# Reciprocal roots by logarithm and exponential on ScalarE, more idle products in the head, and a new order of first loads

## The chip, the cores and the metric

The kernel runs on the 8 cores of one Trainium2 chip, as two dies of four cores. Each core has its own engines (TensorE for products, VectorE, ScalarE, GpSimd, SyncE for issuing DMAs) and does its own share of the images; no core waits for another. The metric is the device time of one execution in microseconds (us), which is that of the slowest core. Median before: 135.97 us of 3 runs (135.74 to 136.36).

## The reference, cut to what matters

32 images of 224x224 are cut into 28x28 patches of 8x8, embedded to 64 features, 32 text tokens of each image are appended (816 tokens), then one attention layer and one layer of experts follow, each behind a normalisation and with a residual.

```python
h = einsum('bnk,dk->bnd', patches(x), W) + b          # 784 tokens of 64
h = concatenate([h, txt], axis=1)                     # 816 tokens
h = h + attn(layernorm(h))                            # softmax over 816 keys, 64 features
h = h + ffn(layernorm(h))                             # router, top 2 of 6 experts, 3 layers each

def layernorm(x): return (x - mean(x)) / sqrt(var(x) + 1e-5)
```

All arithmetic is in float32. The reciprocal root of the variance is needed for each token, twice.

## The kernel before

A core has 4 images. An image's 816 tokens stand in rows of 102 partitions by 8 groups of 64 features (`h1`), in 4 double tiles. Image 0 is normalised in two halves (`PARTS`), the others whole.

The way of image 0 through the head, with the lines of its operations: `embed` (855) multiplies patches by the embedding weights on TensorE; VectorE adds the token bias (`add_bias`, 1587), sums the features (`total1`, 1593) and subtracts the mean (`subtract1`, 1614); ScalarE squares (1312); VectorE sums the squares (`variance1`, 1626); GpSimd raises the variance to the power -0.5 (`root1`, 669); VectorE multiplies (`norm1`, 504); TensorE turns the rows into columns (`norm1_turned`, 866); ScalarE copies them to `x1` (1340). Query and key weights are first multiplied together: `prepare_turned` (816), `turned_copy` on ScalarE (1275), `prepare_score` (823), `score_high`. Then come `query` (877), `query_copy` (1350), and the seven `scores` (890), of each of which VectorE takes the row maxima (1649). `diagonal` on GpSimd (659) lays the maxima out, and `shift` (904) adds them to the query product in two halves, h = 0 and 1. From there `scores_t` (913) makes the scores again, turned and shifted, ScalarE exponentiates them (`exps`, 1374), and `attend` (935) sums them up with the keys. The second normalisation is made of the same steps with GpSimd's root (`root2`), and the experts follow (1018, 1032, 1053).

The order of the work is written out by hand for every engine, as a list of calls at the end of its block; an engine takes its queue in order. `BANK_USES` gives the order in which TensorE fills the 8 PSUM banks and which bank each product uses; a product waits until the former holder of its bank has been read.

`wake(0, n)` (809) is one idle product: 128x128 zeros against 512 columns of bfloat16 zeros, into bank 7. It reads nothing that is loaded, and nobody reads it. Five of them (805) run ahead of everything on TensorE, six more stand in the head.

Loads: SyncE issues the patches of image 0 in two parts, then query, patches 1, first, patches 2 and 3, late, other (551 to 559); ScalarE's queue issues embed_w, early (bias and identity in one pack of 128 KB) and text (1268 to 1270). VectorE waits for early and eps ahead of everything but its first memset; GpSimd waits for early before `fold` (744), TensorE before the first `norm1_turned`. ScalarE's table of functions is loaded by the compiler, ahead of the first activation (1459). SyncE stores and reloads the key rows through memory, and later the expert shares.

```python
def root(b, k, p=0):                                  # GpSimd, before
    pool.wait_ge(var_ready[k][b], p + 1)
    values, into = (tokens_of(x[k][:, b, :], b, k, p) for x in (var, rstd))
    pool.tensor_tensor(into, values, tokens_of(minus_half[:, :], b, k, p), ALU.pow
                       ).then_inc(rstd_ready[k][b], 1)
```

## Time and profile before

| | |
|---|---|
| median of 3 runs | 135.97 us |
| the profiled execution's own time | 135.9 us |
| its span (first to last instruction, slowest core, 2) | 133.9 us |
| spans of the 8 cores | 129.5 to 133.9 us |
| TensorE busy | 126.4 us (94%), 807 products |
| VectorE, ScalarE, GpSimd busy | 85.8, 63.7, 43.0 us |
| GpSimd, reciprocal roots (line 669) | 13.9 us in 9 |

A profile shows one execution. Times are from the first instruction of the core named. An entry of the timeline gives start, duration, engine, line, operation, what it writes and reads, how many of them, and in brackets how long the engine stood idle before it and what released it. The ends of products are modelled, so a busy TensorE need not be at its peak. PEclk is the granted share of TensorE's clock in a stretch: 1.00 is 2.4 GHz, 0.50 is 1.2 GHz, and a value between is a mean of the two.

### The profile page before, as it was taken

The page shows a single profiled execution, that of the slowest core. Times are in us where ns is not written, and L with a number is a line of the kernel's source. Part 1 is how long each engine was busy: PE and PEld are TensorE (multiplying, and loading weights), DVE is VectorE, ACT ScalarE, POOL GpSimd, SP SyncE. Part 2 cuts the span into 40 slices and gives each one's busy share as a digit, 9 for nine tenths or more (in the row PEclk, how much of TensorE's full clock was granted, in tenths as well). Part 3 has the DMA queues.
Part 4 walks back from the last instruction along what each step waited for, and adds up shares of the span by engine and source line. Part 5 has one row for each costly group of instructions (what it writes and reads, how often), then busy time and mean ns, then how long its engine had stood idle before and what let it go on. Part 6 is the DMA issues. An engine that isn't in the chain of part 4 may idle for free.

```text
span 133.9 us, 2388 instructions; the slowest of 8 cores (129.5 to 133.9 us)
## 1 busy us (share of the span) xinstructions
PE 126.4 (94%) x807; PEld 63.1 (47%) x807; DVE 85.8 (64%) x177; ACT 63.7 (48%) x125; POOL 43.0 (32%) x63
## 2 busy tenths in 40 slices
PE   6998999999999999899999999999999999999980
PEld 1665465534333445345446336444546554443640
DVE  0366175724894874788602958688987978865760
ACT  3132611258714667796302768645596435615110
POOL 6055261891299524304510354183004000000000
PEclk9999999999999999999999999999999999999999
DMA  4891310120002301240000000006359803940015
GB/s 114 170 279 23 71 39 0 21 47 0 0 0 54 77 2 39 58 99 6 0 0 0 5 0 0 0 6 174 87 130 233 171 0 88 235 130 0 5 31 156
DMA packets 10876, 8.53 MB, mean 64 GB/s; under 512 B 7868, under 2 KB 9161, under 8 KB 10860
## 3 DMA queue, kind: packets, MB, share of 16 engines
q1 hardware_dynamic: 10568, 8.15, 25.0%
q10 hardware_dynamic: 296, 0.23, 0.9%
q8 instruction: 7, 0.11, 0.3%
q14 instruction: 5, 0.04, 0.1%
HBM read 6.54 MB, written 1.73 MB: 62 GB/s over the span
## 4 chain that ended last, share of the span: by engine, by line
PE 89%; DVE 3%; DMA 2%; ACT 2%; issue 1%
PE work L913 15%; PE work L935 14%; PE work L890 7%; PE work L1032 7%; PE work L1018 6%; PE work L855 6%; PE work L1053 5%; PE work L877 3%; PE work L953 3%; PE work L940 2%; DMA patches<-in_patches 2%; PE work L921 2%; PE work L866 2%; PE work L1066 2%; PE work L809 2%; PE work L1005 2%
## 5 line engine op out<-in xcount | busy, mean ns | idle before, releaser
L1649 DVE TENSOR_REDUCE minus_max<-work 128x1 f32<-128x816 f32 (+1 forms) x28 | 27.7, 1005 | 16.8 <-PE work L890 16.6
L913 PE MATMUL work<-shifted,x 64*128 64x408 f32 x96 | 24.0, 574 | 0.8 <-DVE xc L1663 0.4
L1374 ACT ACTIVATE probs<-work 128x816 f32<-128x816 f32 x24 | 20.3, 848 | 7.2 <-PE work L913 6.9
L669 POOL TENSOR_TENSOR rstd<-var,minus_half 102x8 f32<-102x8 f32 (+1 forms) x9 | 13.9, 1542 | 27.4 <-DVE var L1626 24.4
L935 PE MATMUL work<-probs,keys 128*64 128x408 f32 x96 | 20.3, 518 | 0.0
L890 PE MATMUL work<-x_hi,query_hi 64*128 64x408 f32 x56 | 15.1, 522 | 0.7 <-DVE minus_max L1649 0.3
L1778 DVE SCALAR_TENSOR_TENSOR scaled<-work,minus_b,spread 128x816 f32<-128x816 f32 x12 | 12.7, 1064 | 3.5 <-PE work L1032 2.7
L913 PEld LDWEIGHTS work<-shifted,x 64*128 64x128 f32 x96 | 8.3, 195 | 8.2 <-issue 5.8
L890 PEld LDWEIGHTS work<-x_hi,query_hi 64*128 64x128 f32 x56 | 6.5, 210 | 11.8 <-issue 11.5
L1455 ACT ACTIVATE act<-work 128x816 f32<-128x816 f32 x12 | 10.0, 854 | 4.0 <-PE work L1018 3.9
L1032 PE MATMUL work<-act,late 64*64 64x408 f32 x48 | 10.7, 510 | 0.0
L1032 PE MATMUL work<-act,other 64*64 64x408 f32 x48 | 10.4, 511 | 0.0
L1018 PE MATMUL work<-x,expert_w 64*64 64x408 f32 x96 | 9.7, 504 | 0.0
L935 PEld LDWEIGHTS work<-probs,keys 128*64 128x64 f32 x96 | 6.0, 136 | 7.3 <-issue 6.8
L855 PE MATMUL work<-embed_w,patches 128*98 128x128 f32 x32 | 8.1, 433 | 0.2 <-DMA patches<-in_patches 0.2
L1053 PE MATMUL work<-scaled,late 64*64 64x408 f32 x72 | 8.2, 503 | 0.0
L855 PEld LDWEIGHTS work<-embed_w,patches 128*98 128x98 f32 x32 | 6.9, 282 | 2.1 <-DMA embed_w<-in_embed 1.1
L1312 ACT ACTIVATE sq<-xc 102x512 f32<-102x512 f32 (+1 forms) x9 | 5.2, 582 | 5.2 <-DVE xc L1614 4.9
L659 POOL TENSOR_TENSOR max_diag<-fold,minus_max 128x320 fp32r<-128x320 f32 (+1 forms) x6 | 3.4, 561 | 12.5 <-PE work L890 10.3
L531 POOL TENSOR_TENSOR h<-xc,h 102x512 f32<-102x512 f32 x3 | 3.8, 1267 | 10.4 <-DVE xc L1663 10.4
L1626 DVE TENSOR_REDUCE var<-sq 102x8 f32<-102x520 f32 (+1 forms) x9 | 5.7, 632 | 2.1 <-ACT sq L1312 2.1
L1593 DVE TENSOR_REDUCE total<-h 102x8 f32<-102x512 f32 (+1 forms) x9 | 5.6, 621 | 1.4 <-POOL h L531 1.1
(136 smaller groups left out, 184.7 us busy)
## 6 DMA issues: line engine op xcount, KB each, us to landing
spread<-share_rows SPq DMA_DIRECT2D x18, 204.0 KB, 4.4
key_rows<-lifted_rows SPq DMA_DIRECT2D x8, 102.0 KB
keys<-key_rows SPq DMA_DIRECT2D x8, 96.0 KB
out<-h SPq DMA_DIRECT2D x3, 192.0 KB
late<-in_late SPq DMA_DIRECT2D x1, 409.5 KB, 7.4
patches<-in_patches SPq DMA_DIRECT2D x1, 392.0 KB, 6.2
last_keys<-key_rows SPq DMA_DIRECT2D x16, 6.0 KB
patches<-in_patches SPq DMA_DIRECT2D x2, 98.0 KB, 3.1
```

The lines of the kernel that those rows point to most:

```text
L669: pool.tensor_tensor(into, values, tokens_of(minus_half[:, :], b, k, p), ALU.pow).then_inc(rstd_ready[k][b], 1)
L855: mm = pe.matmul(bank(u)[0:SEEN, i * P:(i + 1) * P], patches[:, b, t * SEEN:(t + 1) * SEEN], embed_w[:, :], start=True, stop=True)
L890: mm = pe.matmul(bank(u, h)[:, 0:HALF], query_hi[rows, b % 2, t * P:(t + 1) * P], x1_hi[rows, b % 2, :], start=True, stop=True)
L913: mm = pe.matmul(bank(u, r)[:, 0:HALF], x1[rows, b % RING, k * P:(k + 1) * P], side(shifted[rows, b % 2, :], h), start=True, stop=True)
L935: mm = pe.matmul(part(u)[rows], keys[:, b % RING, t, :], side(probs[:, b % 2, t, :], h), start=(t == 0), stop=False)
L1018: mm = pe.matmul(bank(u, h)[HALVES[j ^ h], 0:HALF], expert_w[rows, e * D:(e + 1) * D], x2[rows, b % RING, :], start=True, stop=True)
L1032: mm = pe.matmul(bank(u, h)[HALVES[j], 0:HALF], (other_w2 if h else w2)[rows, q, HALVES[j]], act1[rows, b % 2, q, h, :], start=True, stop= ...
L1053: mm = pe.matmul(bank(u, j)[HALVES[h], 0:HALF], w3[rows, q, :], scaled[rows, q, h, :], start=(q == 0), stop=(q == PAIRS - 1))
L1374: act.activation(probs[:, b % 2, 2 * k:2 * k + 2, h * HALF:(h + 1) * HALF], pair(u), ACT.Exp, scale=SCALE).then_inc(read[u.bank], 1)
L1455: act.activation(act1[:, b % 2, q, :, :], pair(u), ACT.Relu).then_inc(read[u.bank], 1)
L1649: dve.tensor_reduce(minus_max[0:n, b, t:t + 1], pair(u)[0:n], AX.XY, ALU.max, negate=True).then_inc(read[u.bank], 1)
L1778: dve.scalar_tensor_tensor(out=scaled[:, q, :, :], in0=pair(u), scalar=minus_b2[:, q:q + 1], in1=spread[:, b % 2, q, :, :], op0=ALU.max, o ...
```

## The change

Roots. GpSimd's power is dropped; ScalarE does each root as an Ln and an Exp with scale -0.5, on one table set that is loaded by a call at the head of its list. Idle products: 22 behind the first five instead of 6. Loads: the pack early is loaded as two DMAs, the bias ahead of the text, the identity behind it, and SyncE waits for the text before its later issues. The maxima of image 0 are laid out in four pieces instead of three. The lists of all engines and the banks are written anew.

```diff
-MAX_TILES = [(range(0, 4), range(4, 6), range(6, NT))] + ...
+MAX_TILES = [(range(0, 3), range(3, 4), range(4, 6), range(6, NT))] + ...
...
@@ SyncE
                 sp.dma_start(patches[:, 0, cols], patches_in[0][:, cols]).then_inc(patches0_loaded[p], 16)
+            sp.wait_ge(text_loaded, 16)
             sp.dma_start(query_pack[:, :], query_in).then_inc(query_loaded, 16)
...
@@ GpSimd
-            pool.wait_ge(early_loaded, 16)
+            pool.wait_ge(ident_loaded, 16)
+            pool.wait_ge(bias_loaded, 16)
             pool.tensor_tensor(fold[:, :], ident[:, 0:D], ident[:, D:P], ALU.add).then_inc(fold_made, 1)
             pool.wait_ge(fold_made, 1)
 
-            root1(0, 0)
-            root1(0, 1)
             lift(0)
             subtract1(1, 0)
-            root1(1, 0)
+            add_bias(2, 0)
+            diagonal(0, 0)
+            diagonal(0, 1)
             norm1(1, 0)
...
@@ TensorE
             def norm1_turned(b, p):
                 if b == 0:
-                    pe.wait_ge(early_loaded, 16)
+                    pe.wait_ge(ident_loaded, 16)
...
+            wake(0, 0)
+            wake(0, 1)
+            wake(0, 2)
+            wake(0, 3)
             embed(0, 0)
             embed(0, 1)
-            wake(0, 0)
+            wake(0, 4)
+            wake(0, 5)
+            wake(0, 6)
+            wake(0, 7)
+            wake(0, 8)
+            wake(0, 9)
+            wake(0, 10)
+            wake(0, 11)
+            wake(0, 12)
             prepare_turned(0)
-            wake(0, 1)
+            wake(0, 13)
+            embed(1, 0)
+            wake(0, 14)
+            wake(0, 15)
+            norm1_turned(0, 0)
             prepare_score(0)
-            wake(0, 2)
-            embed(1, 0)
-            norm1_turned(0, 0)
-            wake(0, 3)
             norm1_turned(0, 1)
+            prepare_first(0)
+            wake(0, 16)
             query(0)
-            prepare_first(0)
-            wake(0, 4)
+            wake(0, 17)
+            wake(0, 18)
+            wake(0, 19)
             scores(0, 0)
             embed(2, 0)
             scores(0, 1)
...
             scores(0, 4)
-            wake(0, 5)
+            wake(0, 20)
+            wake(0, 21)
             scores(0, 5)
-            norm1_turned(1, 0)
             shift(0, 0)
             scores(0, 6)
+            norm1_turned(1, 0)
             scores_t(0, 0)
+            scores_t(0, 1)
             query(1)
-            scores_t(0, 1)
             shift(0, 1)
             scores_t(0, 2)
...
@@ ScalarE
             act.dma_start(embed_w[:, :], embed_in).then_inc(embed_loaded, 16)
-            act.dma_start(early[:, :], early_in).then_inc(early_loaded, 16)
+            bias_columns = columns(EARLY, "token_bias")
+            act.dma_start(token_bias[0:SEEN], early_in[0:SEEN, bias_columns]).then_inc(bias_loaded, 16)
             act.dma_start(h1[SEEN:ROWS, :, :], text_in).then_inc(text_loaded, 16)
+            act.dma_start(ident, early_in[:, columns(EARLY, "ident")]).then_inc(ident_loaded, 16)
...
+            def root(b, k, p=0):
+
+                act.wait_ge(var_ready[k][b], p + 1)
+                values, into = (tokens_of(x[k][:, b, :], b, k, p) for x in (var, rstd))
+                act.activation(into, values, ACT.Ln).then_inc(logs_made[k][b % 2], 1)
+                act.wait_ge(logs_made[k][b % 2], b // 2 * len(PARTS[b % 2] if k == 1 else WHOLE[b]) + p + 1)
+                act.activation(into, into, ACT.Exp, scale=-0.5).then_inc(rstd_ready[k][b], 1)
...
+            act.preload_act_table_set("natural_log_exp_and_others")
             act.wait_ge(warm_made, 1)
             act.activation(warm[:, :], warm[:, :], ACT.Exp)
 
             square1(0, 0)
+            square1(0, 1)
             turned_copy(0)
-            square1(0, 1)
+            root1(0, 0)
+            root1(0, 1)
             copy1(0, 0)
+            copy1(0, 1)
             score_high(0)
-            copy1(0, 1)
             query_copy(0)
             square1(1, 0)
             first_high(0)
             embed_copy(2, 0)
+            root1(1, 0)
             embed_copy(3, 0)
...
@@ VectorE
             dve.memset(idle_w[:, :], 0.0).then_inc(awake, 1)
-            dve.wait_ge(early_loaded, 16)
+            dve.wait_ge(bias_loaded, 16)
             dve.wait_ge(eps_made, 2)
 
             add_bias(0, 0)
-            add_bias(0, 1)
             total1(0, 0)
             subtract1(0, 0)
+            add_bias(0, 1)
             total1(0, 1)
+            subtract1(0, 1)
             variance1(0, 0)
-            subtract1(0, 1)
             variance1(0, 1)
...
             scale_pair(3, 2)
+            sum_moe(2)
             moe_copy(3, 1)
-            sum_moe(2)
             add_moe(3, 0)
+            add_moe(2, 0)
             add_moe(3, 1)
-            add_moe(2, 0)
```

The second normalisation's roots move in the same way: root2(0) to root2(3) leave GpSimd's list and stand on ScalarE behind square2 of their image, or, for images 1 to 3, a few operations behind it.

## Rows read from the trace of the kernel before

**Rows 1.** Spans and mean granted clock of the cores, three of eight

```profile
core 2: 133.9 us, clock 0.998
core 3: 129.5 us, clock 0.965
...
core 5: 129.7 us, clock 0.995
```

**Rows 2.** Busy time by stretch: cores 0, 5, 3 and 2, one line each

```profile
18.00:21.00 3.00, 2.90 (x13) 1.89 (x12) 2.01 (x3) 0.60 (x1) 2.71 (x2) 0.50 0.03 6
...
18.00:21.00 3.00, 2.58 (x15) 1.54 (x15) 2.90 (x4) 0.60 (x1) 2.55 (x3) 1.00 0.15 33
...
21.00:24.00 3.00, 2.78 (x11) 1.35 (x10) 1.87 (x3) 1.06 (x2) 2.85 (x6) 0.59 0.27 61
...
80.00:100.00 20.00, 20.00 (x162) 10.09 (x164) 16.58 (x53) 12.89 (x29) 6.26 (x6) 1.00 0.24 60
```

The columns of rows 2 are the stretch, its length, the busy time (and instructions) of TensorE's products, its weight loads, VectorE, ScalarE and GpSimd, the granted clock, the DMA share and GB/s.

**Rows 3.** Timeline of core 2, TensorE's products in the head

```profile
1.20 2.31 PE L805 MATMUL work<-idle_w 128*128 128x512 bf16 x5 [1.20 <-DVE idle_w L1803]
...
3.71 2.13 PE L855 MATMUL work<-embed_w,patches 128*98 128x128 f32 x8 [0.20 <-DMA patches<-in_patches]
...
12.59 1.73 PE L877 MATMUL work<-x,score_w 64*128 64x408 f32 x4 [0.52 <-ACT x L1340]
...
15.41 0.71 PE L890 MATMUL work<-x_hi,query_hi 64*128 64x408 f32 x2
...
30.32 0.68 PE L904 MATMUL work<-max_diag,all_ones 128*128 128x408 f32 x1
```

**Rows 4.** Timeline of core 5, the same products and the first maximum

```profile
13.27 0.95 PE L877 MATMUL work<-x,score_w 64*128 64x408 f32 x4 [0.52 <-ACT x L1340]
...
15.32 0.45 PE L890 MATMUL work<-x_hi,query_hi 64*128 64x408 f32 x2 [0.48 <-issue]
...
15.81 1.01 DVE L1649 TENSOR_REDUCE minus_max<-work 128x1 f32<-128x816 f32 x1 [2.18 <-PE work L890]
...
25.67 0.45 PE L904 MATMUL work<-max_diag,all_ones 128*128 128x408 f32 x1
```

**Rows 5.** Timeline of core 3, first scores and second shift

```profile
14.19 0.45 PE L890 MATMUL work<-x_hi,query_hi 64*128 64x408 f32 x2 [0.48 <-issue]
...
25.55 0.45 PE L904 MATMUL work<-max_diag,all_ones 128*128 128x408 f32 x1
```

**Rows 6.** Timeline of core 2, VectorE, ScalarE and GpSimd in image 0's first normalisation

```profile
4.99 0.42 DVE L1587 TENSOR_TENSOR h<-work,early 98x256 f32<-98x256 f32 x1 [3.85 <-PE work L855]
...
7.44 0.36 ACT L1275 ACTIVATE turned_w<-work 64x256 f32<-64x256 f32 x1
...
8.13 2.40 POOL L669 TENSOR_TENSOR rstd<-var,minus_half 102x4 f32<-102x4 f32 x2 [3.28 <-DVE var L1626]
```

**Rows 7.** Timelines of cores 5 (three rows) and 4 (the last), waits in the head

```profile
5.20 0.43 DVE L1587 TENSOR_TENSOR h<-work,early 98x256 f32<-98x256 f32 x1 [4.06 <-DMA early<-in_early]
...
7.14 0.72 PEld L816 LDWEIGHTS work<-query_pack 65*64 65x64 f32 x4 [0.62 <-DMA query_pack<-in_query]
...
11.52 0.42 DVE L504 TENSOR_TENSOR xn<-xc,rstd 102x256 f32<-102x256 f32 x1 [0.91 <-POOL rstd L669]
...
6.40 0.42 DVE L1593 TENSOR_REDUCE total<-h 102x4 f32<-102x256 f32 x1 [0.49 <-DMA h<-in_text]
```

**Rows 8.** Groups of instructions, core 2: count, busy us, mean ns, idle before them

```profile
L1649 DVE TENSOR_REDUCE minus_max<-work 128x1 f32<-128x816 f32 (+1 forms) x28 | 27.7, 1005 | 16.8 <-PE work L890 16.6
...
L669 POOL TENSOR_TENSOR rstd<-var,minus_half 102x8 f32<-102x8 f32 (+1 forms) x9 | 13.9, 1542 | 27.4 <-DVE var L1626 24.4 <-PE work L913 2.9
...
L1459 ACT ACT_TABLE_LOAD x1 | 1.3, 1283 | 2.3 <-issue 2.3
...
L1413 ACT ACTIVATE gap_exp<-gap 102x8 f32<-102x8 f32 x4 | 0.9, 214 | 0.9 <-DVE gap L1717 0.9
```

**Rows 9.** DMA issues, core 2: KB each, median us to landing

```profile
early<-in_early ACTq DMA_DIRECT2D x1, 128.0 KB, 3.2
```

More of the change, by code:

```diff
@@ new lines @@
+    (0, ("wake", 16), 7, 1),
+    (0, ("query",), 0, 2),
+    (0, ("wake", 17), 7, 1),
+    (0, ("wake", 18), 7, 1),
+    (0, ("wake", 19), 7, 1),
+    (0, ("scores", 0), 2, 2),
+    (2, ("embed", 0), 5, 1),
+    (0, ("scores", 1), 2, 2),
+    (0, ("scores", 2), 4, 2),
+    (3, ("embed", 0), 6, 1),
+    (0, ("scores", 3), 2, 2),
+    (0, ("scores", 4), 4, 2),
+    (0, ("wake", 20), 7, 1),
+    (0, ("wake", 21), 7, 1),
+    (0, ("scores", 5), 2, 2),
+    (0, ("shift", 0), 0, 1),
+    (0, ("scores", 6), 4, 2),
@@ L123 @@
+    (1, ("norm1", 0), 0, 1),
+    (0, ("scores_t", 0), 2, 2),
+    (0, ("scores_t", 1), 4, 2),
+    (1, ("query",), 2, 2),
+    (0, ("shift", 1), 1, 1),
+    (0, ("scores_t", 2), 4, 2),
+    (1, ("scores", 0), 6, 2),
+    (0, ("scores_t", 3), 0, 2),
+    (1, ("scores", 1), 4, 2),
     (0, ("scores_t", 4), 6, 2),
-    (1, ("scores", 1), 0, 2),
+    (1, ("scores", 2), 0, 2),
     (0, ("scores_t", 5), 4, 2),
-    (1, ("scores", 2), 6, 2),
+    (1, ("scores", 3), 6, 2),
     (0, ("blend",), 0, 1),
-    (1, ("scores", 3), 4, 2),
@@ L153 @@
-    (2, ("shift", 1), 5, 1),
-    (2, ("scores_t", 0), 2, 2),
+    (0, ("attn",), 4, 2),
+    (1, ("scores_t", 2), 2, 2),
+    (2, ("shift", 0), 6, 1),
+    (3, ("scores", 0), 4, 2),
+    (2, ("shift", 1), 7, 1),
+    (1, ("scores_t", 3), 2, 2),
+    (2, ("scores_t", 0), 6, 2),
     (3, ("scores", 1), 4, 2),
+    (2, ("scores_t", 1), 2, 2),
     (1, ("scores_t", 4), 6, 2),
-    (2, ("scores_t", 1), 2, 2),
     (3, ("scores", 2), 4, 2),
+    (2, ("scores_t", 2), 2, 2),
     (1, ("scores_t", 5), 6, 2),
-    (2, ("scores_t", 2), 2, 2),
@@ L179 @@
     (2, ("scores_t", 6), 0, 1),
[L180 to L192 removed]
+    (3, ("scores_t", 2), 2, 2),
+    (2, ("attn",), 4, 2),
+    (0, ("bias",), 7, 1),
@@ L193 @@
+    (1, ("norm2",), 6, 1),
+    (3, ("scores_t", 3), 0, 2),
+    (3, ("scores_t", 4), 2, 2),
+    (0, ("weights",), 4, 1),
+    (3, ("blend",), 5, 1),
+    (1, ("router",), 7, 1),
+    (1, ("logits",), 0, 1),
+    (3, ("scores_t", 5), 2, 2),
+    (3, ("scores_t", 6), 4, 1),
+    (2, ("norm2",), 6, 1),
     (2, ("router",), 7, 1),
-    (2, ("logits",), 1, 1),
-    (0, ("expert_w",), 2, 1),
-    (3, ("attn",), 4, 2),
+    (2, ("logits",), 0, 1),
     (1, ("weights",), 6, 1),
+    (0, ("expert_w",), 7, 1),
@@ L211 @@
-    (1, ("hidden2", 1), 2, 2),
-    (3, ("norm2",), 5, 1),
-    (0, ("back",), 0, 2),
-    (3, ("router",), 2, 1),
-    (3, ("logits",), 7, 1),
-    (2, ("weights",), 6, 1),
-    (1, ("hidden2", 2), 4, 2),
-    (1, ("moe",), 2, 2),
+    (0, ("hidden1", 2), 6, 2),
+    (0, ("hidden2", 1), 4, 2),
+    (2, ("hidden1", 0), 0, 2),
+    (0, ("moe",), 2, 2),
+    (0, ("hidden2", 2), 6, 2),
+    (1, ("hidden2", 0), 0, 2),
+    (1, ("hidden1", 2), 4, 2),
+    (2, ("hidden1", 1), 6, 2),
+    (3, ("norm2",), 4, 1),
@@ L228 @@
-    (3, ("spread", 0), 2, 2),
-    (3, ("spread", 1), 0, 2),
-    (3, ("spread", 2), 6, 2),
-    (2, ("hidden2", 2), 2, 2),
-    (3, ("hidden2", 0), 0, 2),
-    (3, ("hidden2", 1), 6, 2),
-    (3, ("hidden2", 2), 2, 2),
+    (2, ("hidden2", 0), 0, 2),
+    (3, ("hidden1", 2), 2, 2),
+    (1, ("back",), 6, 2),
+    (3, ("weights",), 5, 1),
+    (2, ("hidden2", 1), 2, 2),
+    (3, ("hidden2", 0), 0, 2),
+    (3, ("spread", 0), 4, 2),
+    (3, ("spread", 1), 6, 2),
+    (3, ("spread", 2), 2, 2),
+    (2, ("hidden2", 2), 4, 2),
@@ L235 @@
+    (2, ("moe",), 6, 2),
+    (3, ("hidden2", 1), 2, 2),
+    (3, ("hidden2", 2), 4, 2),
     (3, ("moe",), 0, 2),
-    (3, ("back",), 6, 2),
-    (2, ("back",), 2, 2),
+    (3, ("back",), 2, 2),
+    (2, ("back",), 4, 2),
 )
@@ L398, in encoder_kernel @@
         last_cut = sem("last_cut")
+        logs_made = {k: [sem(f"logs_made{k}_{b}") for b in range(2)] for k in (1, 2)}
         warm_made = sem("warm_made")
@@ L1142, in _ @@
             scores(2, 5)
+            query(3)
+            scores(2, 6)
+            attn(0)
             scores_t(1, 2)
-            scores(2, 6)
-            scores_t(1, 3)
-            query(3)
-            attn(0)
             shift(2, 0)
```

370 lines of the change are left out of this document (171 added, 199 removed).

## The prediction

> **What bounds the kernel now.** I read the cores first [rows 1]. The time is the slowest core's span (core 2, 133.9 us) plus what lies around it: the profiled execution took 135.9 us, so 2.0 us are outside the span, and it stands 0.1 us under the median of 135.97. Cores 3 and 5 do the same work in 129.5 and 129.7 us, so some 4 us are lost on core 2, and the question is where.
>
> The chain of waits that ends last runs nearly all through TensorE, so next comes TensorE's clock by stretch [rows 2]. Between 18 and 21 us core 0 has a granted clock of 0.50 (the 1.2 GHz level) and core 5 has 1.00 (2.4 GHz). Core 2 prints 0.998 for its whole span [rows 1], but its products say otherwise: in the timelines the first score pair takes 0.71 us on core 2 and 0.45 on core 5, the query product 1.73 against 0.95 [rows 3, 4]. Core 2 was at the lower level for its whole head. From the first scores to the second shift of image 0 (line 904, for which all maxima of image 0 must be known) core 5 needs 25.67 - 15.32 = 10.35 us and core 2 needs 30.32 - 15.41 = 14.91. What follows is alike: from the second shift to the end of the span 103.6 us on core 2, 104.0 on core 5, 103.9 on core 3 [rows 1, 3 to 5]. In that part TensorE shows 20.00 us busy in 20 [rows 2]. So the kernel is a fixed body of some 103.7 us behind a head of 25.6 to 30.3 us, and the head hangs on the clock.
>
> **Part by part.**
>
> *Idle products.* Behind the first five their number goes from 6 to 22. Four more stand ahead of the first embedding. Five take 2.31 us, of which the last, with its end, is some 0.6, so one costs 0.43 us at the lower level, and nine in a row from 1.20 end at 5.03 us [rows 3]. The first embedding started at 3.71, so it is 1.3 us later, and nothing hides that, as VectorE has nothing else to do. VectorE's bias add comes 1.28 us behind the embedding's start (4.99 - 3.71) [rows 3, 6]: at 6.3 us, or at 5.6 where the clock has risen by then. Nine more stand ahead of the product that turns the query weights: 3.8 us at the lower level, 1.9 at the higher. They cover a wait that is there anyway (below). In return TensorE is fed without a pause from 1.2 to over 8 us. I take it that the clock rises on every core by about 8 us and holds. The bounds of the stretch from first scores to second shift: 10.35 us if it holds as on core 5, 14.91 if it never rises. I take 10.0 to 10.4, nearest to core 5, because its head differs from core 2's in nothing but the clock, and because the waits in which a core can fall back are the ones now filled.
>
> The Trainium skill ("TensorE: Matmul & The Clock Gate", section "What's actually happening") puts the penalty of the clock's ramp at less than 1% of a typical kernel's span. Here the rows speak against it: 14.91 - 10.35 = 4.56 us on core 2, 3.4% of its span; by that sentence the whole gain would be at most 1.3 us.
>
> *Roots.* Nine powers on GpSimd, 13.9 us in all [rows 8], the two halves of image 0 in 2.40 us together [rows 6], the other seven 1.64 us each, become an Ln and an Exp on ScalarE with a semaphore between. A ScalarE operation on 102x8 takes 0.214 us [rows 8], so a root costs about 0.45. The Ln itself stands in no row; bounds 0.4 (as short as that row) and 1.2 (no better than the power). In image 0 the second normalisation waits 0.91 us for its power [rows 7]. Against the gain: both squares and turned_copy (0.36 us [rows 6]) stand ahead of the roots on ScalarE, so both roots of image 0 now wait for the query weights. The seven later roots put 7 x 0.45 = 3.2 us more on ScalarE, beside TensorE's full body; that is free while ScalarE is not late there, and what GpSimd loses, 11.5 us, lay beside it too. If that cover goes, 3.2 us is the price.
>
> *Table.* One load of 1.28 us now [rows 8] and one then. Started by hand behind four DMA issues instead of three it ends near 4 us, ahead of the first square at about 7. Nothing.
>
> *DMAs.* On ScalarE's queue the bias goes ahead of the identity, with the text third of four. Core 5's VectorE waited for the 128 KB pack until 5.20, core 4's for the text until 6.40 [rows 7]. The early bias arrives under the products that now stand ahead of the embedding, so its own gain is nil; the text I put at 5.3 to 6.0. SyncE now waits for the text before it issues query, patches 1, first, patches 2 and 3, late and both halves of other: seven issues move some 3.5 to 4 us later. The query weights, which arrived at 7.14 on core 5 [rows 7], need an issue and some 2.6 to 3.2 us (3.2 is the landing of the pack [rows 9]): 8.2 to 9.0. That is what the nine idle products cover, at either level. Patches of image 1 follow at about 9, just in time for their embedding. Behind these issues on SyncE stand the stores of key_rows, due only after image 0 is normalised at 11, when the queue is empty again; late and other are read long after the second shift. Cost nothing; if the text comes at 7 instead, all of the head moves by 1.
>
> *Sum of the head.* Query weights turned at 8.8 to 9.4, turned_copy to 9.8, two roots to 10.7, second normalisation 0.42: 11.1 us. Before it ended at 11.94 on core 5 (11.52 + 0.42) [rows 7] and, behind the powers that ended at 10.53, at about 10.95 on core 2 [rows 6]: later embeddings and quicker roots cancel. From that point core 5 took 3.4 us to its first scores (11.94 to 15.32), which gives 14.5 us here, and up to 15.2 where the clock rises late. Plus 10.0 to 10.4: second shift at 24.5 to 25.6, on the slowest core 25.3.
>
> *Orders.* All engines' orders and bank numbers are written anew, and the maxima of tiles 0 to 3 leave in two pieces instead of one. The same products, maxima and copies are issued. Seven maxima at 1.005 us [rows 8] and one variance make a floor of some 8.3 us for the 9.86 from core 5's first maximum (15.81) to its second shift [rows 4], so up to 1.5 us can be had. The body is full, so I take nothing there; bounds -1.0 (the waits of the body that a better order fills) and +1.5 us (a root or a copy that comes late). In the tail the last addition is half of image 3 instead of the whole of image 2, 0.2 us at most, taken as 0.
>
> Total: 25.3 + 103.7 + 2.0 = **131.0 us**, against 135.9 profiled and 135.97 median.
>
> **Rivals.**
>
> A. *One core falls back.* The time is the slowest of eight. Core 3 had risen, fell to 0.59 between 21 and 24 us [rows 2], during the maxima, and took 11.36 us from 14.19 to 25.55 where core 5 took 10.35 [rows 4, 5]. TensorE will still wait for VectorE there, with two idle products in place of one. Price 1.0 us for one stretch, 2 to 2.5 for two: 132.0 to 133.5. Chance 0.20.
>
> B. *The clock matters less.* If the late embedding comes through in full (1.3 us), and the maxima pace the head so that only half of the 4.56 us comes back, the time is 134 to 135.3 us. The skill's sentence would lead here. Against it speaks core 5, which does the same work. Chance 0.08.
>
> C. *The products are in the way* (the other side). TensorE takes its queue in order. If the clock is at the lower level until the second nine are through, the weights are turned only at 5.03 + 2.13 + 3.84 + 1 = 12.0 us, while on core 5 they could start at 7.14 [rows 3, 7], and the first scores move from 15.4 to 18.5 or later. It decides where the turned weights come after about 10.5 us on the slowest core and the clock then gives nothing back: +3 to +4.2 us, 139 to 140 us. For it: core 2's TensorE worked with short pauses from 1.2 us on, and its clock did not rise. Against: its work was products with a weight load before each, and never nine long ones in a row. Chance 0.05.
>
> D. *The table does not do what it says*, and loads return around the roots: four on image 0's path, 4 x 1.28 = 5.1 us: 136 us. The code loads one set once. Chance 0.02. The Trainium skill ("ScalarE: Activation LUTs", section "Table sets: the hidden batching unit") lists Exp and Ln together in the set that is loaded here.
>
> E. *A wash.* The clock is gained, but the body's new order, or ScalarE's 3.2 us in it, gives 4 us back: 135.3 to 136.6. Chance 0.05.
>
> **Numbers.** Forecast 0.60 (its own range 129.4 to 132.0), A 0.20, B 0.08, E 0.05, C and D 0.07. A measurement of this kernel can tell about 0.5% from no change: under 135.3 is faster, over 136.65 slower. Faster 0.87, same 0.06, slower 0.07. The range goes from 129.4 (second shift at 24.0, 0.3 us off the body) to 133.4 (A's dear end); some 0.18 lie outside.
>
> **What would show it.** Right: 22 idle products behind the first five; on every core the score pair at 0.45 us, and full clock from about 8 us on; first embedding at 4.8 to 5.1, first scores at 14.3 to 15.3, second shift at 24.3 to 25.8 with all cores within 1.3 us, 103.7 us from there; no power on GpSimd, eighteen short operations on ScalarE, one table load. Wrong: score pairs of 0.7 us on some core (A, C), query weights turned after 10.5 us (C), TensorE waiting for ScalarE in the body (E).

## The result, and the profile after

The change takes the kernel from 136.17 us (135.74 to 136.37, 4 runs) to **130.96 us** (130.56 to 131.69, 4 runs): ratio 0.963, 95% interval 0.958 to 0.968. The forecast was 131.0. Here and later, medians and ratios leave out executions in which one die is slower than the other; that leaves e2 two executions and e6 one, both without a ratio, and it is not done for the kernel before in the set of e5, e6, e7 and e9, where it would leave 2 of 13. The profiled execution of after took 130.56 us, its slowest core has a span of 128.7 us, and 1.9 us lie outside.

The spans and mean granted clocks of three of the cores, to be set beside [rows 1]:

```profile
core 2: 128.5 us, clock 0.991
core 3: 127.9 us, clock 1.000
...
core 6: 128.7 us, clock 1.000
```

The spread is down to 127.9 to 128.7 us over all eight, where it was 129.5 to 133.9; in the other three executions of the change the slowest core has 128.9 to 129.8 us. Core 2, the slowest before, is an ordinary core now. Core 3 had fallen back for one stretch [rows 2] and no longer does.

The timeline of core 6 in the head, which answers to [rows 3 to 7]:

```profile
1.20 2.31 PE L817 MATMUL work<-idle_w 128*128 128x512 bf16 x5 [1.20 <-DVE idle_w L1859]
3.30 1.91 PE L821 MATMUL work<-idle_w 128*128 128x512 bf16 x4
5.01 1.37 PE L867 MATMUL work<-embed_w,patches 128*98 128x128 f32 x8
5.16 0.38 SPq L571 DMA_DIRECT2D query_pack<-in_query  x1
6.09 0.42 DVE L1642 TENSOR_TENSOR h<-work,early 98x256 f32<-98x256 f32 x1 [4.95 <-PE work L867]
6.22 2.10 PE L821 MATMUL work<-idle_w 128*128 128x512 bf16 x9
8.26 0.65 PE L828 MATMUL work<-query_pack 65*64 65x128 f32 x4
9.03 0.36 ACT L1305 ACTIVATE turned_w<-work 64x256 f32<-64x256 f32 x1
9.15 0.42 DVE L1681 TENSOR_REDUCE var<-sq 102x4 f32<-102x260 f32 x1
9.29 0.19 ACT L1367 ACTIVATE rstd<-var 102x4 f32<-102x4 f32 x1
9.51 0.20 ACT L1369 ACTIVATE rstd<-rstd 102x4 f32<-102x4 f32 x1
...
9.75 0.76 DVE L522 TENSOR_TENSOR xn<-xc,rstd 102x256 f32<-102x256 f32 x2 [0.17 <-ACT rstd L1369]
...
14.28 0.45 PE L902 MATMUL work<-x_hi,query_hi 64*128 64x408 f32 x2 [0.35 <-issue]
...
24.53 0.45 PE L916 MATMUL work<-max_diag,all_ones 128*128 128x408 f32 x1
```

Read three things here. Nine idle products take 2.10 us, 0.23 each, against 2.31 for the first five, 0.46 each: between them the clock has gone from the 1.2 to the 2.4 GHz level. The product of the query weights starts at 8.26 with no wait behind the nine, which end there; it needs 0.65 us. And the score pair needs 0.45 us, as on core 5 before [rows 4], not the 0.71 of core 2 [rows 3]. VectorE waits 0.17 us for the first root and not at all for the second, where the second power cost it 0.91 [rows 7].

The same marks over the eight cores, in us (an ordinary table worked out from their timelines):

| | before | after |
|---|---|---|
| first scores | 13.61 to 15.77 | 13.66 to 14.58 |
| first scores to second shift | 10.35 to 14.91 | 10.24 on every core |
| second shift | 25.55 to 30.32 | 23.91 to 24.82 |
| second shift to first expert product | 64.45 to 64.69 | 65.01 to 65.04 |
| first expert product to the end | 38.8 to 39.6 | 38.6 to 39.1 |

The first scores come 0.7 us earlier on the mean of the eight cores. Most of the gain is made between them and the second shift, 2.9 us on the mean and 4.7 on core 2. On cores 3 and 5, which were the fastest before, the spans are 1.6 and 1.4 us shorter. Busy time by stretch on core 6, columns as in [rows 2]:

```profile
18.00:24.00 6.00, 5.25 (x26) 2.46 (x27) 5.37 (x7) 3.30 (x7) 5.08 (x8) 1.00 0.02 4
...
60.00:80.00 20.00, 19.57 (x126) 9.84 (x122) 13.94 (x35) 10.49 (x23) 5.01 (x5) 1.00 0.00 1
```

Note GpSimd's 5.08 us of 6 in the first stretch: two of the experiments turn on this number. The groups that answer to [rows 8] (one of the 22 idle products is missing from the records):

```profile
L1369 ACT ACTIVATE rstd<-rstd 102x8 f32<-102x8 f32 (+1 forms) x9 | 1.9, 208 | 0.3
...
L1367 ACT ACTIVATE rstd<-var 102x8 f32<-102x8 f32 (+1 forms) x9 | 1.9, 206 | 2.1 <-DVE var L1681 2.1
...
L1503 ACT ACT_TABLE_LOAD x1 | 1.3, 1283 | 2.5 <-issue 2.5
...
L821 PE MATMUL work<-idle_w 128*128 128x512 bf16 x21 | 6.4, 429 | 0.0
```

### The profile page after: what moved, and what is told of

Its sections match the earlier page's. It is cut to its first block, busy times and chain, and to the rows that moved or that the text cites. A ratio compares the mean times of both kernels' runs of the same rounds, so it can differ in the third digit from the quotient of the medians.

```text
span 128.7 us, 2431 instructions; the slowest of 8 cores (127.9 to 128.7 us)
## 1 busy us (share of the span) xinstructions
PE 120.5 (94%) x822; PEld 58.5 (45%) x823; DVE 86.9 (68%) x177; ACT 66.5 (52%) x143; POOL 29.1 (23%) x55
## 4 chain that ended last, share of the span: by engine, by line
PE 84%; DVE 7%; ACT 4%; issue 3%; DVEq 0%
PE work L925 14%; PE work L947 13%; PE work L1044 7%; PE work L1030 7%; PE work L902 6%; PE work L1065 5%; PE work L821 4%; PE work L867 3%; PE work L889 3%; PE work L965 2%; PE work L1078 2%; PE work L952 2%; ACT probs L1419 2%; PE work L817 2%; PE work L1060 2%
## 5 line engine op out<-in xcount | busy, mean ns | idle before, releaser
L1704 DVE TENSOR_REDUCE minus_max<-work 128x1 f32<-128x816 f32 (+1 forms) x28 | 27.6, 1004 | 15.2 <-PE work L902 12.3
L925 PE MATMUL work<-shifted,x 64*128 64x408 f32 x96 | 22.1, 545 | 0.6 <-ACT probs L1419 0.3
L902 PE MATMUL work<-x_hi,query_hi 64*128 64x408 f32 x56 | 13.8, 467 | 1.0 <-issue 0.3
L902 PEld LDWEIGHTS work<-x_hi,query_hi 64*128 64x128 f32 x56 | 6.0, 183 | 10.6 <-issue 9.6
L1044 PE MATMUL work<-act,late 64*64 64x408 f32 x48 | 10.1, 510 | 0.0
L678 POOL TENSOR_TENSOR max_diag<-fold,minus_max 128x320 fp32r<-128x320 f32 (+1 forms) x6 | 3.4, 561 | 19.6 <-PE work L902 13.8
L821 PE MATMUL work<-idle_w 128*128 128x512 bf16 x21 | 6.4, 429 | 0.0
L1410 ACT ACTIVATE shifted<-work 128x408 f32<-128x408 f32 x8 | 4.0, 511 | 4.6 <-PE work L916 4.5
L1030 PEld LDWEIGHTS work<-x,expert_w 64*64 64x64 f32 x96 | 3.6, 132 | 4.3 <-issue 4.2
```

Source lines behind the costliest of these rows:

```text
L821: pe.matmul(bank(take(b, "wake", n)), idle_w[:, 0:P], idle_w[:, :], start=True, stop=True)
L902: mm = pe.matmul(bank(u, h)[:, 0:HALF], query_hi[rows, b % 2, t * P:(t + 1) * P], x1_hi[rows, b % 2, :], start=True, stop=True)
L925: mm = pe.matmul(bank(u, r)[:, 0:HALF], x1[rows, b % RING, k * P:(k + 1) * P], side(shifted[rows, b % 2, :], h), start=True, stop=True)
L1030: mm = pe.matmul(bank(u, h)[HALVES[j ^ h], 0:HALF], expert_w[rows, e * D:(e + 1) * D], x2[rows, b % RING, :], start=True, stop=True)
L1044: mm = pe.matmul(bank(u, h)[HALVES[j], 0:HALF], (other_w2 if h else w2)[rows, q, HALVES[j]], act1[rows, b % 2, q, h, :], start=True, stop= ...
L1704: dve.tensor_reduce(minus_max[0:n, b, t:t + 1], pair(u)[0:n], AX.XY, ALU.max, negate=True).then_inc(read[u.bank], 1)
```

## Experiments

The theory to test: the products give nearly all of the gain, by the clock; roots, orders and loads give little. The rivals: the roots or the new orders do it; or some of the products are useless and could go.

### One part alone

**e1**, the kernel before with the 16 new products, at the places that they have in the change:

```diff
+            wake(0, 6) ... wake(0, 9)
             embed(0, 0)
             embed(0, 1)
-            wake(0, 0)
+            wake(0, 10) ... wake(0, 17)
             prepare_turned(0)
...
+            wake(0, 18)
             norm1_turned(0, 0)
...
             wake(0, 4)
+            wake(0, 19)
+            wake(0, 20)
             scores(0, 0)
...
             wake(0, 5)
+            wake(0, 21)
             scores(0, 5)
```

> The kernel before with sixteen more idle products at the places where the change has them, and nothing else. Theory (the clock): most of the gain is TensorE's clock, and the rest of the change only pays for the late embedding. Every core at 0.45 us per score pair; but the embedding is 1.3 us late and the two powers in a row stay, so first scores at about 15.5, second shift at 25.9, span 129.5, time 131.5 (ratio 0.967). Rival (the rest of the change, roots, loads and orders, is what gains): the products only delay the head: 135.5 to 137.5.

Measured: 132.12 us (131.45 to 132.39, 4 runs) against 135.79, ratio 0.971 (0.965 to 0.978), 0.6 us above what was expected. On all eight cores the clock rises between 4.1 and 7.1 us and holds; first scores to second shift is 10.36 us, where it was up to 14.91. So the products alone bring 3.7 us. The slowest core still lies some 1 us further out than in the change (129.5 to 130.4 us over the four executions, against 128.7 to 129.8), and the first scores come at 14.04 to 15.51 us, against 13.66 to 14.58. The powers are still there; e5 shows how much of that is theirs. Core 1:

```profile
9.22 1.07 POOL L685 TENSOR_TENSOR rstd<-var,minus_half 102x4 f32<-102x4 f32 x1 [3.63 <-DVE var L1658]
...
12.00 0.42 DVE L520 TENSOR_TENSOR xn<-xc,rstd 102x256 f32<-102x256 f32 x1 [0.90 <-POOL rstd L685]
```

VectorE waits the same 0.90 us for the second power as in [rows 7], and its second normalisation ends at 12.42, where core 6 of the change ends it at 10.51.

**e6**, the kernel before with the roots on ScalarE, and **e5**, the same with the 16 products as well:

```diff
@@ GpSimd
-            root1(0, 0)
-            root1(0, 1)
...
@@ ScalarE
+            act.preload_act_table_set("natural_log_exp_and_others")
...
             square1(0, 0)
             turned_copy(0)
+            root1(0, 0)
             square1(0, 1)
+            root1(0, 1)
             copy1(0, 0)
```

> The kernel before with the roots on ScalarE alone; six idle products. Theory: image 0 is normalised 0.8 us sooner, but the clock stays a matter of chance for each core: 135.0 to 135.5, ratio 0.993 to 0.997, and some cores at 0.7 us per score pair. Rival (roots off GpSimd gain in the body as well): under 134.

> The kernel before with the sixteen idle products and with the roots on ScalarE (Ln, Exp, one table loaded by hand); its own orders, banks and loads otherwise. Theory (clock and head roots make all the gain): the first transposition comes 2.1 us behind the start of the query weights' product instead of 2.9, the rest of the head as with the products alone: 0.8 us faster than that, 131.3, ratio about 0.965, level with the change or up to 0.4 us slower. Rival (the new orders gain by themselves): still 132.0, ratio 0.971.

Measured: e6 took 133.45 us in one execution, and all four lie between 133.45 and 136.78, where the kernel before has 133.71 to 137.19 over 13. This measurement can't tell them apart, and it settles neither expectation. Which cores get the full clock is chance, as before: in the profiled execution three of eight rise only at 31 us. e5 took 132.01 us (131.37 to 133.2, 4 runs) against 136.2, ratio 0.970 (0.964 to 0.977), level with e1's 0.971 from another set of runs. The roots do what they should in the head (first scores 13.67 to 15.23 against 14.04 to 15.51), and the wait of VectorE is down to 0.17 us. That is 0.3 us, and it is lost again behind the second shift: from there to the first expert product all eight cores take 64.8 to 64.9 us, where e1 takes 64.45. The profiled execution is the slowest of the four (133.2 us), and two of its cores lose more in the experts. Core 0 of e5:

```profile
11.37 0.42 DVE L521 TENSOR_TENSOR xn<-xc,rstd 102x256 f32<-102x256 f32 x1 [0.17 <-ACT rstd L1363]
...
101.44 1.07 DVE L1827 SCALAR_TENSOR_TENSOR scaled<-work,minus_b,spread 128x816 f32<-128x816 f32 x1 [3.23 <-DMA spread<-share_rows]
...
102.56 0.92 PE L1061 MATMUL work<-scaled,late 64*64 64x408 f32 x8 [1.83 <-DVE scaled L1827]
```

In the experts VectorE stands 3.23 us for the reloaded shares and TensorE 1.83 us behind it; from the first expert product to the end it is 41.2 us here and 40.8 on core 1, but 38.8 to 39.8 on the other six (38.8 to 40.1 in e1), so this end is no steady cost of the roots. Whether ScalarE's extra work makes something late in the orders of before is not shown. The rival's 132.0 us was right: in the orders of before the roots bring nothing.

### The change with one part undone

**e4**, the change with the loads of before (one pack early, no wait on SyncE):

```diff
-            sp.wait_ge(text_loaded, 16)
             sp.dma_start(query_pack[:, :], query_in).then_inc(query_loaded, 16)
...
-            act.dma_start(token_bias[0:SEEN], early_in[0:SEEN, bias_columns]).then_inc(bias_loaded, 16)
+            act.dma_start(early[:, :], early_in).then_inc(early_loaded, 16)
             act.dma_start(h1[SEEN:ROWS, :, :], text_in).then_inc(text_loaded, 16)
-            act.dma_start(ident, early_in[:, columns(EARLY, "ident")]).then_inc(ident_loaded, 16)
```

> The changed kernel with the loads of before: one pack of bias and identity, text behind it, SyncE not waiting for the text. Theory: the early bias and text lie under the nine idle products ahead of the embedding and the nine behind it, so nothing moves: 131.0, within 0.3. Rival (the text or the pack binds): on some cores VectorE's first sum waits for the text until 6.4 us or the bias add waits for the pack, 0.2 to 0.6 us more. Rival (SyncE's wait costs): 130.5 with the query weights turned earlier.

Measured: 130.67 us (130.65 to 130.72, 4 runs), ratio 0.961 (0.956 to 0.967). The third part of the change, bias and text first, is worth nothing here. On all eight cores VectorE's first bias add (5.4 to 6.2 us) waits for TensorE's embedding and not for the pack, and the sum behind it does not wait for the text: the four idle products ahead of the embedding cover both.

**e2**, the change with six of its 22 products, about where the kernel before has its six:

```diff
-            wake(0, 0) ... wake(0, 3)
             embed(0, 0)
             embed(0, 1)
             wake(0, 4)
-            wake(0, 5) ... wake(0, 12)
...
-            wake(0, 14)
             wake(0, 15)
...
-            wake(0, 18)
-            wake(0, 19)
             scores(0, 0)
...
             wake(0, 20)
-            wake(0, 21)
```

> The changed kernel with sixteen of its 22 idle products taken out, the six left standing where the kernel before has its six. Theory (the clock): some cores stay at or fall to 1.2 GHz in the head, score pairs of 0.7 us there, spans of the cores apart by 3 us or more again, time 133.5 to 135. Rival (roots, loads and orders gain): as fast as the change or faster by the 1.3 us of the earlier embedding, 129.5 to 131.

Measured: 137.38 and 137.93 us in two executions, against 135.79 (134.88 to 136.62), some 1.4% slower than before, without an interval. Both expectations missed, in the direction of the theory and beyond it: without the products the new orders are no better than the old ones, and probably worse. Three cores rise at 4.6 to 4.9 us and fall again at about 8, to stay down until about 32; four others rise only at 23.7 to 24.0. Core 7, busy time by stretch:

```profile
9.00:12.00 3.00, 3.00 (x14) 2.27 (x13) 1.86 (x4) 0.37 (x2) 0.62 (x1) 0.50 0.87 218
12.00:18.00 6.00, 5.44 (x18) 2.89 (x19) 1.75 (x3) 2.58 (x8) 1.28 (x2) 0.50 0.32 93
18.00:24.00 6.00, 5.61 (x21) 3.33 (x20) 3.49 (x5) 1.50 (x4) 2.10 (x3) 0.50 0.14 32
```

TensorE prints 5.4 to 5.6 us busy in 6 and its granted clock is 0.50 all the same: a nearly full bar is no sign that the clock is up.

**e3**, the change with the nine roots as powers on GpSimd, at the places of the former list; all else, products included, stays:

```diff
@@ GpSimd
+            root1(0, 0)
+            root1(0, 1)
             lift(0)
             subtract1(1, 0)
             add_bias(2, 0)
             diagonal(0, 0)
             diagonal(0, 1)
+            root1(1, 0)
             norm1(1, 0)
...
@@ ScalarE
-            root1(0, 0)
-            root1(0, 1)
```

> The changed kernel with all nine roots as powers on GpSimd again, each ahead of the normalisation that needs it; table load by hand, products, loads and other orders stay. Theory: only image 0's two roots lie on the path: 2.40 us of powers in place of 0.76 us of ScalarE's four operations, the second normalisation ends 1.3 us later, TensorE had 0.2 us of slack there: 132.0 (ratio to before 0.970), body unchanged. Rival (GpSimd's 11.5 us in the body matter too): 133 or more. Rival (roots on the path covered by the idle products and the query weights): 131.0.

Measured: 137.07 us (136.74 to 137.22, 10 runs), ratio 1.009 (1.006 to 1.012): 6 us slower than the change. The theory's 132.0 missed, and the rival "133 or more" holds. Little of it is in image 0's roots, as the first scores come at 14.0 to 14.9 us (13.7 to 14.6 in the change). From there to the second shift it is 13.0 to 13.8 us instead of 10.24, and 67.2 instead of 65.03 to the experts. TensorE's waits on core 1 show where:

```profile
23.07 0.94 PE L887 MATMUL work<-early,xn 102*128 102x102 f32 x4 [1.76 <-POOL xn L522]
...
37.42 0.57 PE L887 MATMUL work<-early,xn 102*128 102x102 f32 x4 [1.05 <-POOL xn L522]
...
90.06 0.57 PE L984 MATMUL work<-early,xn 102*128 102x102 f32 x4 [0.96 <-POOL xn L531]
```

All three are waits for a normalisation on GpSimd, which stands behind a power. The first is that of image 1, from 21.31 to 23.07 us; the other two make 2.0 of the 2.2 us that are lost ahead of the experts. On all eight cores the clock, up since 4 to 6.4 us, falls between 21.2 and 23.5 us, during the first wait or within 0.1 us of its end, and stays down for 3.4 to 6.8 us.

**e9** asks whether only the place of that power was bad. Root and normalisation of image 1 go ahead of the layout of the maxima (the edit against e3):

```diff
             subtract1(1, 0)
+            root1(1, 0)
+            norm1(1, 0)
             add_bias(2, 0)
             diagonal(0, 0)
             diagonal(0, 1)
-            root1(1, 0)
-            norm1(1, 0)
```

> The changed kernel with all roots on GpSimd as in e3, but image 1's root and normalisation ahead of the layout of the maxima, where the kernel before has them. Theory (e3's 6 us come from image 1's normalisation, which stood behind the root on GpSimd and left TensorE waiting until its clock fell): clock holds at 1.00 from 7 us on all cores, 131.8 to 132.5. Rival (GpSimd with the roots is simply too slow for these orders everywhere): 135 or more, waits of TensorE in the body stay.

Measured: 136.92 us (136.48 to 137.37, 10 runs) against 136.2, a ratio of 1.005 by these medians; the interval of 1.011 to 1.024 rests on two executions of the kernel before. It is level with e3 either way, and the rival (135 or more) was right. Core 7:

```profile
17.10 1.67 POOL L688 TENSOR_TENSOR rstd<-var,minus_half 102x8 f32<-102x8 f32 x1 [2.53 <-DVE var L1681]
18.85 1.04 POOL L522 TENSOR_TENSOR xn<-xc,rstd 102x512 f32<-102x512 f32 x1
19.85 1.26 POOL L707 TENSOR_TENSOR h<-h,early 98x512 f32<-98x512 f32 x1
21.07 1.18 POOL L678 TENSOR_TENSOR max_diag<-early,minus_max 128x384 fp32r<-128x384 f32 x2
22.30 0.46 PE L925 MATMUL work<-max_diag,all_ones 128*128 128x408 f32 x1 [1.57 <-POOL max_diag L678]
...
28.73 0.71 PE L925 MATMUL work<-max_diag,all_ones 128*128 128x408 f32 x1
```

The same core by stretch:

```profile
18.00:21.00 3.00, 2.53 (x15) 1.22 (x13) 2.85 (x5) 0.60 (x1) 2.92 (x3) 1.00 0.11 23
21.00:24.00 3.00, 1.39 (x7) 0.95 (x7) 1.78 (x3) 0.83 (x3) 3.00 (x5) 0.84 0.02 5
24.00:30.00 6.00, 6.00 (x18) 2.56 (x18) 1.37 (x3) 3.38 (x6) 3.94 (x8) 0.51 0.13 28
```

GpSimd is busy 5.92 us of the six from 18 to 24. A power of 1.67 us has no room in that queue: behind the normalisation it makes image 1 late (e3), ahead of it it makes the maxima late, and TensorE waits 1.57 us at the first shift. With the wait comes a second cost: the granted clock goes from 1.00 to 0.51, and the second shift's product takes 0.71 us. From the first scores to the second shift core 7 takes 13.81 us, 3.57 more than in the change; less the wait, 2.0 us are left for the lower clock and whatever else is late there. The two later waits for GpSimd stay as well (1.05 and 0.96 us). So in the new orders the roots must leave GpSimd, and in the old ones (e5) leaving brings nothing.

### Which products

**e7** leaves out the four ahead of the embedding, **e8** the nine ahead of the query weights, and **e10** keeps those thirteen and leaves out the nine late ones (from wake(0, 13) on):

```diff
@@ e7
-            wake(0, 0) ... wake(0, 3)
             embed(0, 0)
@@ e8
             embed(0, 1)
-            wake(0, 4) ... wake(0, 12)
             prepare_turned(0)
@@ e10
-            wake(0, 13) ... wake(0, 21)
```

> The changed kernel without the four idle products ahead of the first embedding. Theory (they buy the clock at 1.3 us): embedding at 3.4 us, bias add 1 us earlier; if the nine behind it raise the clock on all cores by 8 us anyway, 130.0 to 130.3; if not, some core at 1.2 GHz and 132 or more. I lean to the clock rising, since from 3.4 us on TensorE has no pause, with the gain eaten by the later rise: 130.3.

> The changed kernel without the nine idle products between image 0's embedding and the query weights; the four in front stay, and the nine behind. Theory (the front and the embedding raise the clock, and behind them the nine merely stretch TensorE's queue): the query weights are turned at 7.2 to 7.6 as they arrive, the clock has risen by 6.7 on most cores, but with a pause of 1 to 2 us in front of the query weights one or more cores fall back: spans apart by over 2 us, 132 to 134. Rival (they are superfluous): clocks hold everywhere, 130.5.

> The changed kernel with the thirteen idle products ahead of the query weights, and without the nine behind them (around the transpositions, ahead of the scores, and two within them). Theory (each wait of the head needs its own): the clock rises on all cores by 7 us and then falls on some of them between 10 and 22 us: score pairs of 0.7 us, 132.5 to 134.5. Rival (once risen it holds): 130.8.

Measured: e7 130.93 us (130.42 to 131.6, 3 runs), ratio 0.962 (0.956 to 0.968); e8 131.16 us (130.47 to 131.5, 3 runs), ratio 0.964 (0.957 to 0.970); e10 133.98 us (133.87 to 134.86, 3 runs), ratio 0.985 (0.979 to 0.991). Beside the 130.96 of the change, e7's gain and e8's loss did not come; e10's loss did, as its theory had it.

Neither of the early groups is worth anything that can be told from the noise as long as the other is there: in the profiled executions the clock rises by 6.2 us in e7 and by 6.9 in e8, and holds. In the other two of e8 it does not hold everywhere: three cores have a mean clock of 0.981 to 0.984 and spans of 129.4 to 129.7 us, as a core of e10 has that fell back for one stretch (core 3, 0.981 and 129.1), while no core of the change is under 0.990 in four executions. So the nine may be worth a few tenths. In e7 the embedding starts at 3.4 us and nothing comes of it; on core 4 TensorE then stands for patches 1, which SyncE issued at 5.65, behind the text:

```profile
5.65 0.34 SPq L572 DMA_DIRECT2D patches<-in_patches  x1
...
9.58 1.09 PE L867 MATMUL work<-embed_w,patches 128*98 128x128 f32 x8 [1.53 <-issue]
```

(The row prints "issue"; the last part of those patches lands at 9.49 us, just ahead of the product that reads them.) In e8 the query weights show when they really arrive, once nothing stands ahead of their product. Core 1:

```profile
6.77 0.41 PEld L828 LDWEIGHTS work<-query_pack 65*64 65x64 f32 x4 [0.64 <-DMA query_pack<-in_query]
```

6.8 to 7.4 us over the cores, not 8.2 to 9.0.

The late ones, only nine of 22 and short, are what holds the clock. Without them (e10) four cores are as fast as in the change (10.24 us from first scores to second shift) and four fall back: cores 3 and 6 for one stretch at about 22 us (11.3 us), core 4 from 16.3 to 26.5 (13.3) and core 1 from 14.5 to 28.1 (14.55). Core 1's products, then its stretches:

```profile
13.61 0.45 PE L902 MATMUL work<-x_hi,query_hi 64*128 64x408 f32 x2 [1.10 <-issue]
...
20.84 0.71 PE L902 MATMUL work<-x_hi,query_hi 64*128 64x408 f32 x2 [0.85 <-DVE minus_max L1695]
...
28.16 0.45 PE L916 MATMUL work<-max_diag,all_ones 128*128 128x408 f32 x1
```

```profile
12.00:18.00 6.00, 4.75 (x23) 3.07 (x20) 3.35 (x4) 2.97 (x9) 2.29 (x2) 0.71 0.44 114
18.00:24.00 6.00, 5.09 (x20) 2.96 (x21) 4.21 (x6) 1.60 (x5) 4.05 (x6) 0.50 0.02 3
24.00:30.00 6.00, 6.00 (x21) 2.45 (x23) 1.29 (x3) 3.78 (x7) 3.83 (x7) 0.65 0.15 34
```

This core had its scores at 13.61 us, before any core of the change, and lost 4.3 us behind them. The slowest span is 132.0 us, 3.3 more than in the change, and the medians differ by 3.0 us.

**g1** and **g2** try to beat the change. Loads as before, since e4 shows that nothing hangs on them; then g1 is without the four front products, and g2 keeps one in front and seven of the nine behind:

```diff
@@ g1, with the loads of e4
-            wake(0, 0) ... wake(0, 3)
             embed(0, 0)
@@ g2, with the loads of e4
             wake(0, 0)
-            wake(0, 1) ... wake(0, 3)
             embed(0, 0)
             embed(0, 1)
...
-            wake(0, 11)
-            wake(0, 12)
```

> A version meant to be faster: the changed kernel with the loads of before (SyncE does not wait for the text) and without the four idle products ahead of the embedding. Theory (without the four the clock rises all the same by 6.2 us, and what then held the head was the patches of image 1, issued behind the text): embedding at 3.3 to 4.1, first scores at 12.8 to 13.6, spans 127.0 to 128.0, 129.9. Rival (the front four and the wait were both harmless as the head is bound elsewhere): 130.7 as with the loads of before alone.

> As g1, with one idle product ahead of the embedding, in the gap before its weights arrive, and seven behind it in place of nine. Theory (the nine still hold the query weights back by two products, 0.4 us at 2.4 GHz, and the one in front costs nothing): 129.6 to 129.9, spans 126.8 to 127.8. Rival (fewer products leave a core at 1.2 GHz in some executions): median over 130.5 and a wider spread.

Measured: g1 131.7 us (130.73 to 132.28, 6 runs), ratio 0.965 (0.961 to 0.970), above both of its expectations. Without the front products the loads do bind: on seven of eight cores VectorE's first sum waits 0.4 to 1.0 us for the text, and one core rises only at 8.9 us. g2 130.78 us (129.88 to 131.6, 6 runs), ratio 0.959 (0.954 to 0.965): an interval that overlaps the change's, and executions in two groups, three near 130.0 and three near 131.5. The spans of its profiled execution, one of the slower three, suggest why:

```profile
core 2: 126.8 us, clock 1.000
...
core 7: 129.8 us, clock 1.000
```

Core 2 is 1.1 us faster than any core of the change's profiled execution. On core 7 TensorE's products show that the clock has not risen yet:

```profile
5.42 1.14 PE L864 MATMUL work<-embed_w,patches 128*98 128x128 f32 x4 [0.63 <-DMA patches<-in_patches]
6.35 3.19 PE L818 MATMUL work<-idle_w 128*128 128x512 bf16 x7
9.48 1.03 PE L825 MATMUL work<-query_pack 65*64 65x128 f32 x4
...
15.71 0.45 PE L899 MATMUL work<-x_hi,query_hi 64*128 64x408 f32 x2 [0.35 <-issue]
```

The seven take 3.19 us, 0.46 each, where the change's nine took 2.10; the rise comes at about 10.3 us, and the first scores 1.1 us later than on the change's slowest core. Here waking less pays on most cores and loses on the one whose clock comes late, and the time is the slowest core's. That fewer products make such cores more frequent is likely but not shown: the change's own slowest execution (131.69 us) also has a core of 129.8 us at a mean clock of 1.000. No version tried is measurably faster than the change.

## Why the prediction came out right, and where its steps did not

*Head and body.* Shown. 103.7 us was forecast from the second shift to the end; 103.7 to 104.2 was measured. TensorE runs through the body with one wait for another engine of over 0.2 us between 36 and 70 us, 0.33 us for ScalarE's exponentials. Inside it the new orders lose 0.6 us (65.03 against 64.45) ahead of the experts and win part of it back behind them. Half of the 0.6 us is waiting: core 6 of the change has 0.33 us there and 0.43 at 78.3 us for VectorE, core 5 before had one wait of 0.46. The other half stays open; all of it lies inside the bounds of -1.0 and +1.5 that the step gave. One of its sums is off: seven maxima and a variance of 0.69 us make a floor of 7.7 us and not 8.3. Nothing was added up from it.

*The clock.* Shown, by e1 from one side and e10 from the other. For the forecast of 10.0 to 10.4 us, 10.24 was measured on every core. The step's nine products "end at 5.03 us" only in the sense that the next product can start then (the embedding started at 4.90 to 5.01); by its own terms the last ends at 5.2, as it does in the trace. e1 sizes the products' share: 3.7 of the 5.2 us. The Trainium skill ("TensorE: Matmul & The Clock Gate", section "What's actually happening") puts the ramp's penalty at less than 1% of a typical span. The measurement differs and decides: products that compute nothing took 2.9% (2.2 to 3.5%) off this kernel, because its slow cores stayed at the lower level, or fell back to it, for up to 30 of 134 us, far beyond a ramp at the start. The prediction kept that sentence out of its sum.

*Query weights.* The step missed, by 1.4 to 1.6 us, and in the kernel's favour. It made them arrive at 8.2 to 9.0 us and so hold the product. In e8, where nothing stands ahead of it, the product starts at 6.8 to 7.4 us; in the change it waited for the idle ones instead (it starts at 7.81 to 8.73 on the eight cores). The term that was mis-sized is the landing: 2.6 to 3.2 us were taken, the upper from the 128 KB pack, and in e8 this load of 65 KB needs 1.8 to 2.0 us from its issue to the product (4.85 to 6.77 on core 1). The issue came earlier too: SyncE issued the query weights at 5.16 to 5.33 us, so the text had landed by then, where 5.3 to 6.0 was forecast. Hence the second normalisation ended at 10.51 instead of 11.1, and the first scores came at 13.7 to 14.6 instead of 14.5 to 15.2. The second shift on the slowest core was put at 25.3 us and came at 24.8.

*Roots.* Their size was right: 206 + 208 ns, 0.41 us, against 0.45, and 3.7 us in all on ScalarE without a wait of TensorE. The step "what GpSimd loses, 11.5 us, lay beside it too" failed. It is true of the orders of before, where moving the roots gives nothing that could be measured (e5 against e1; e6 tells nothing). It is not true of the new ones: they put four layouts of maxima, two bias additions and a normalisation on GpSimd between 16 and 24 us, with 5.08 us busy in the last six, and with the powers there the kernel takes 6 us more (e3, e9), of which 2.0 us are waits for GpSimd in the body, where the prediction had seen cover. The sum priced roots and orders one by one, each at about nothing in the body; they are one edit. Of the 5.2 us some 1.2 are theirs together (e1's 132.12 to the change's 130.96, across two sets of runs, so its size is uncertain by about as much as the intervals are wide).

*Table.* As forecast: one load of 1283 ns and none after it. The Trainium skill ("ScalarE: Activation LUTs", section "What ACT_TABLE_LOAD costs") gives the same 1283 ns for a load, and the trace agrees.

*Loads.* Put at nothing, and e4 shows nothing (130.67 against 130.96). They matter if the front products go: e7 has TensorE wait 1.5 us for patches 1, g1 has VectorE wait up to 1.0 us for the text.

*Rivals.* A, one core that falls back: not in the change, all eight cores of the profiled execution hold; e10 shows it when the late products are missing, at 3.0 us, above the 1.0 to 2.5 it was priced at. B and C: excluded, by 10.24 us on every core, and by query weights turned no later than 8.73 us. D: one load. E: the body gave 0.6 us back at most, not 4. But a wash is what e3 is, by a path that no rival named: GpSimd's queue, then TensorE's wait, with the clock falling at it.

*Why the total is right.* The head came 0.5 us earlier than summed on the core that was last there, the body was up to 0.5 us longer, and these cancel. The execution whose parts the sum describes took 130.56 us. That the median of four fell within 0.04 us of 131.0 is luck: the steps missed by more.

## What to carry to other kernels

Where cores with the same work have different spans, compare one short product of the same shape on a fast and a slow core: 0.45 against 0.71 us told here what the mean clock of the span (0.998) hid, and idle products in the waits, late short ones above all, made the slow cores fast. Count what the late products hold, not only what the early ones wake: without nine short ones this kernel lost 3.0 us, without four or nine early ones nothing that could be told from the noise. Before an engine's lost work is priced at zero, look at how full that engine's queue will be in the new order, and at what TensorE's clock does at a wait there: in the new orders the nine powers on GpSimd cost 6 us, and in the old ones nothing that could be measured.

## What the runs showed of the hardware that was not expected

Where TensorE had run at full clock for 14 to 17 us and then waited 1.56 to 1.77 us, the clock fell on all eight cores for 3.4 to 6.8 us (e3, e9), between 21.2 and 23.6 us after the start. The fall never came ahead of the wait: on eight of the 16 cores it came during it, the earliest 0.4 us after its start, and on the others up to 1.3 us after its end. In the change TensorE is busy 5.25 us of 6 in the same stretch, and no core falls. But a wait of that length is not enough by itself. Core 0 of e5 waits 1.83 us at 100.7, core 4 of e7 waits 1.53 at 8.05 and core 4 of e8 waits 1.50 at 5.67, all at full clock, and none of the three falls. What else it takes is open.

The clock that a stretch prints is not to be trusted ahead of the first recorded rise: it prints 1.00 there, as it does for core 2 of before over its whole head, with a score pair at 0.71 us and a span mean of 0.998. The durations of equal products tell the level.

ScalarE's Ln costs what its Exp does, 206 against 208 ns on 102x8, so a reciprocal root there takes 0.41 us, against 1.67 for GpSimd's power on the same tile.
